# Gated cross-attention block: softmax division through a DRAM transposition, output projection one chunk later

**Profile.** The page is one execution under the profiler, slowest core; times in us unless marked ns, Lnnn a source line. Parts: engine busy times, 40 slices in busy tenths (PEclk is TensorE's granted clock), DMA queues, the critical chain, the costliest instruction groups (busy, mean ns, idle before and its releaser), DMA issues. The chain is left out here.

```text
span 424.0 us, 6680 instructions
## 1 busy us (share of the span) xinstructions
PE 383.4 (90%) x2230; PEld 208.1 (49%) x2230; DVE 303.2 (72%) x710; ACT 216.8 (51%) x393; POOL 89.5 (21%) x87
## 2 busy tenths in 40 slices
PE   1577789999999999999999999979999999999993
PEld 0344343554545534535545444355755656656552
DVE  4947838858769589488686785258787876976661
ACT  1267346556555565565565556657355454543530
POOL 8606037460330600601504000000110101101000
PEclk9997969999999999999999999999999999999999
DMA  7056659040120300400302200000010110110111
GB/s 214 5 138 156 176 169 344 5 125 0 45 82 2 113 15 2 125 0 15 112 0 68 60 2 2 2 0 2 0 53 0 49 49 0 49 49 0 51 49 53
DMA packets 28526, 25.25 MB, mean 60 GB/s; under 512 B 5888, under 2 KB 27968, under 8 KB 28496
## 3 DMA queue, kind: packets, MB, share of 16 engines
q1 hardware_dynamic: 28352, 24.76, 19.4%
q0 software_dynamic: 144, 0.12, 0.3%
HBM read 15.68 MB, written 9.02 MB: 58 GB/s over the span
## 5 line engine op out<-in xcount | busy, mean ns | idle before, releaser
L708 DVE TENSOR_REDUCE neg_max<-mx_bank 128x2 f32<-128x308 f32 x256 | 106.0, 471 | 18.3 <-PE mx_bank L821 17.3
L544 ACT ACTIVATE probs<-st_bank 128x512 f32<-128x512 f32 x160 | 88.8, 596 | 44.8 <-PE st_bank L838 43.7
L821 PE MATMUL mx_bank<-k_stack,q_stack 126*128 126x308 f16 x256 | 67.3, 304 | 4.3 <-DMA q_stack<-q_scratch 1.8
L131 POOL TENSOR_TENSOR var_eps<-mean_var,eps 128x4 f32<-128x4 f32 x16 | 3.4, 213 | 267.8 <-DVE mean_var L150 267.8
L1350 ACT ACTIVATE n_silu<-n_gate_bank 128x512 f32<-128x512 f32 x48 | 28.6, 596 | 58.5 <-PE n_gate_bank L1441 58.5
L821 PEld LDWEIGHTS mx_bank<-k_stack,q_stack 126*128 126x128 f16 x256 | 23.2, 98 | 59.0 <-DVE neg_max L708 43.0
L1401 DVE SCALAR_TENSOR_TENSOR n_hidden<-n_up_bank,n_silu 128x512 f32<-128x512 f32 x48 | 32.8, 684 | 26.4 <-PE n_up_bank L1441 26.2
L838 PE MATMUL st_bank<-q_stack,k_stack 128*128 128x512 f16 x128 | 45.5, 384 | 1.4 <-ACT probs L544 1.3
L1455 PE MATMUL n_down_bank<-w_d,n_h_hi 128*128 128x256 f16 x192 | 42.9, 273 | 0.9 <-DVE n_h_lo L1381 0.9
L1455 PE MATMUL n_down_bank<-w_d,n_h_lo 128*128 128x256 f16 x192 | 42.8, 273 | 0.0
L852 PE MATMUL pv_bank<-probs,v_main 128*32 128x512 f32 x256 | 34.1, 605 | 0.0
(11 more groups left out here) (124 smaller groups left out, 567.1 us busy)
## 6 DMA issues: line engine op xcount, KB each, us to landing
q_stack<-q_scratch SPq DMA_DIRECT2D x48, 128.0 KB, 2.7
out_dram<-x_sb SPq DMA_DIRECT2D x7, 512.0 KB, 2.9
x_sb<-in_x_dram SPq DMA_DIRECT2D x1, 2560.0 KB, 11.3
q_scratch<-q_hi SPq DMA_DIRECT2D x16, 128.0 KB, 1.7
q_scratch<-q_lo SPq DMA_DIRECT2D x16, 128.0 KB, 2.3
x_sb<-in_x_dram SPq DMA_DIRECT2D x3, 512.0 KB, 5.9
k_stack<-k_scratch SPq DMA_DIRECT2D x12, 77.0 KB, 3.1
wi_gu<-in_w_gate_t_dram SPq DMA_DIRECT2D x1, 768.0 KB, 12.8
```

Of the source, the lines that this page charges most:

```text
L544: act.activation(probs[:, g % 2, slot, :], st_bank[i % 2][:, :], ACT.Exp, scale=EXP_SCALE).then_inc(exp_done, 1)
L708: dve.tensor_reduce(neg_max[:, t, 2 * p:2 * p + 2], mx_bank[m % 3][:, 0:PAIR_KEYS].rearrange("q (r k) -> q r k", r=2), AX.X, ALU.max, nega ...
L821: pe.matmul(mx_bank[m % 3][:, 0:PAIR_KEYS].rearrange("q (r k) -> q r k", r=2), q_stack[0:MAX_ROW, n % 2, p, P * t:P * t + P], keys[0:MAX_R ...
```

**Old kernel.**

- time, median of 3 runs: 427.31 us (424.62 to 427.89)
- time of the profiled execution: 425.93 us
- its span in the profile: 424.0 us
- TensorE matmuls busy: 383.4 us (90%)
- TensorE weight loads busy: 208.1 us (49%)
- VectorE busy: 303.2 us (72%)
- ScalarE busy: 216.8 us (51%)
- GpSimd busy: 89.5 us (21%)
- DMA moved: 25.25 MB, mean 60 GB/s
- granted TensorE clock, mean: 0.981

**Task.**

```python
def cross_attention(q_input, kv_input, key_padding_mask, ...):   # 16 heads of 16
    q = q_input @ W_Q + b_Q
    k = kv_input @ W_K + b_K
    v = kv_input @ W_V + b_V
    ...
    sim = einsum('bhqd,bhkd->bhqk', q, k) / sqrt(D_H)
    sim = where(mask, neg_inf, sim)
    attn = softmax(sim, axis=-1)
    out = einsum('bhqk,bhkd->bhqd', attn, v)
    return out.reshape(B, LQ, D_MODEL) @ W_O + b_O
...
x = x + tanh(g_xattn[0]) * cross_attention(layernorm(x), ctx, mask, ...)
x = x + tanh(g_ffn[0]) * feed_forward(layernorm(x), ...)         # h = silu(gate) * up, hidden 768
```

**Modification.** The copied values of a group of four heads no longer go through TensorE. They are written to DRAM (`pv_scratch`) and read back as two tiles, numerators (`numer`) and denominators (`denom`), each with the 128 dimensions of eight heads on the partitions and the 512 queries along them; the denominator stands there 16 times per head. VectorE takes the reciprocal of a 128x512 tile in place, GpSimd multiplies into `att_t`, and there are two such halves per chunk. The output projection of chunk c-1 and its residual adds stand in iteration c, between the maxima; that of the last chunk stands at the end. The transposes of values and of attention, and the copies of the latter, are gone.

```diff
-    ou = a_sb("ou", [P, 2, CHUNK])
-    rec = a_sb("rec", [P, 2, TILES, 4])
-    att = a_sb("att", [P, TILES, DIM])
+    ou = a_sb("ou", [P, GROUPS, CHUNK])
+    pv_scratch = nc.dram_tensor("pv_scratch", (2, DT, 2 * HEADS // DT, DH, CHUNK), F32).ap()
+    numer = a_sb("numer", [P, DT, CHUNK])
+    denom = a_sb("denom", [P, DT, CHUNK])
...
+    DIVIDE_AT = 14
+    RESIDUAL_AT = (25, 30)
...
+            def store_values(c, g):
+                sp.wait_ge(pv_sb, GROUPS * c + g + 1)
+                at_least(sp, gathered[g // 2], 32 * (c - 1))
+                sp.dma_start(pv_scratch[c % 2, g // 2, 8 * (g % 2):8 * (g % 2) + 8].rearrange("j d n -> (j d) n"),
+                             ou[:, g, :]).then_inc(values_stored[g // 2], 16)
+
+            def gather_values(c, t):
+                sp.wait_ge(values_stored[t], 32 * (c + 1))
+                at_least(sp, att_done, DT * (c - 1) + t + 1)
+                heads = pv_scratch[c % 2, t].rearrange("(j e) d n -> e j d n", e=2)
+                for e, part in enumerate((numer, denom)):
+                    sp.dma_start(part[:, t, :], heads[e]).then_inc(gathered[t], 16)
...
-            for c in range(CHUNKS - 1):
-                stack_max(c + 1)
+            for c in range(CHUNKS):
+                store_values(c, 0)
+                store_values(c, 1)
+                gather_values(c, 0)
+                store_values(c, 2)
+                if c + 1 < CHUNKS:
+                    stack_max(c + 1)
+                store_values(c, 3)
                 if c + 2 < CHUNKS:
-                    stack_q(c + 2)
+                    bounce_q(c + 2, 0, 0)
+                    bounce_q(c + 2, 1, 0)
+                gather_values(c, 1)
+                if c + 2 < CHUNKS:
+                    bounce_q(c + 2, 0, 1)
+                    stack_half(c + 2, 0)
+                    bounce_q(c + 2, 1, 1)
+                    stack_half(c + 2, 1)
...
+            def quotient(c, t):
+                pool.wait_ge(rec_done, DT * c + t + 1)
+                at_least(pool, o_psum, 2 * c)
+                pool.tensor_tensor(att_t[:, t, :], numer[:, t, :], denom[:, t, :], ALU.mult).then_inc(att_done, 1)
...
             for n in range(3, CHUNKS):
+                if n > 3:
+                    quotient(n - 4, 1)
+                quotient(n - 3, 0)
                 prepare(n)
...
+            def divide(c, t):
+                dve.wait_ge(gathered[t], 32 * (c + 1))
+                dve.reciprocal(denom[:, t, :], denom[:, t, :]).then_inc(rec_done, 1)
...
                         for m in range(MX_STEPS[g - 1], MX_STEPS[g]):
+                            if m == DIVIDE_AT and c:
+                                divide(c - 1, 1)
                             max_tile(c + 1, m)
-                    if g >= 2:
-                        normalise(c, g - 2)
-                normalise(c, 2)
+                            if m in RESIDUAL_AT and c:
+                                residual(c - 1, RESIDUAL_AT.index(m))
...
                 if not last_chunk:
                     max_copy(c + 1)
+                divide(c, 0)
                 if c + 2 < CHUNKS:
                     for t in range(DT):
                         xt_low(c + 2, t)
...
             def q_project(n, t, ks=range(DT)):
                 pe.wait_ge(xt_hi_done, DT * n + DT)
                 pe.wait_ge(xt_lo_done, DT * n + DT)
+                at_least(pe, x1_done, 2 * (n - 3) + t + 1)
...
                     maxes(1)
-                    if g >= 2:
-                        at_least(pe, x1_done, 2 * c + g - 3)
-                        norm_transposes(c, g - 2)
+                    if g >= 2 and c:
+                        out_project(c - 1, g - 2)
                     maxes(MX)
...
                 if c + 2 < CHUNKS:
-                    pe.wait_ge(att_done, GROUPS * c + 3)
                     q_project(c + 2, 0)
                     scores(n, 0)
                     scores(n, 1)
-                    pe.wait_ge(at_sb, DT * c + 1)
                     q_project(c + 2, 1)
-                    norm_transposes(c, 3)
                     scores(n, 2)
                     scores(n, 3)
-                    pe.wait_ge(q_lo_done, DT * (c + 2) + 1)
-                    out_project(c, 0, 0)
                     scores(n, 4)
-                    att_transposes(c, 1)
-                    pe.wait_ge(q_lo_done, DT * (c + 2) + 2)
-                    out_project(c, 1, 0)
-                    out_project(c, 0, 1)
-                    out_project(c, 1, 1)
...
```

More of the change, by code:

```diff
@@ L304, in attention @@
     pv_sb = a_sem("pv_sb")
-    nt_psum = a_sem("nt_psum")
+    values_stored = [a_sem(f"values_stored{t}") for t in range(DT)]
+    gathered = [a_sem(f"gathered{t}") for t in range(DT)]
     rec_done = a_sem("rec_done")
     att_done = a_sem("att_done")
-    at_psum = a_sem("at_psum")
-    at_sb = a_sem("at_sb")
     o_psum = a_sem("o_psum")
@@ L318, in xt_banks @@
         return work if n == 1 else mx_bank[1:]
-    nt_bank = [work[0], work[1], work[0], mx_bank[1]]
     v_banks = [st_bank[0], st_bank[1]]
@@ L369, in stack_half @@
                                  ).then_inc(q_stacked[t], 16)
[L371 to L377, removed]
             def stack_max(n):
@@ L514, in _ @@
             for n in range(3, CHUNKS):
+                if n > 3:
+                    quotient(n - 4, 1)
+                quotient(n - 3, 0)
                 prepare(n)
+            quotient(CHUNKS - 4, 1)
+            quotient(CHUNKS - 3, 0)
             inverse_deviation(pool, CHUNKS, stats_done, pool_step, var_eps, mean_var, eps, minus_half, rstd)
             normalise_x(CHUNKS)
+            for c in range(CHUNKS - 3, CHUNKS - 1):
+                quotient(c, 1)
+                quotient(c + 1, 0)
+            quotient(CHUNKS - 1, 1)
         @block.scalar
@@ L548, in pv_copy @@
                 act.wait_ge(pv_psum, GROUPS * c + g + 1)
[L549 to L555, removed]
+                at_least(act, values_stored[g // 2], 32 * c)
+                act.copy(ou[:, g, :], pv_bank[:, :]).then_inc(pv_sb, 1)
             def prepare_q(n):
@@ L616, in _ @@
                         xt_copy(c + 2, t)
-                at_copy(c, 0)
                 pv_copy(c, GROUPS - 1)
@@ L630, in _ @@
                     exp_tile(c + 1, 3)
-                    at_copy(c, 1)
                     exp_tile(c + 1, 4)
                     continue
-                at_copy(c, 1)
                 if c + 1 < CHUNKS:
@@ L763, in _ @@
                         for m in range(MX_STEPS[g - 1], MX_STEPS[g]):
+                            if m == DIVIDE_AT and c:
+                                divide(c - 1, 1)
                             max_tile(c + 1, m)
-                    if g >= 2:
-                        normalise(c, g - 2)
-                normalise(c, 2)
+                            if m in RESIDUAL_AT and c:
+                                residual(c - 1, RESIDUAL_AT.index(m))
+                if last_chunk:
+                    divide(c - 1, 1)
+                    for u in range(2):
+                        residual(c - 1, u)
                 if not last_chunk:
                     max_copy(c + 1)
+                divide(c, 0)
                 if c + 2 < CHUNKS:
@@ L781, in _ @@
                     dve.tensor_scalar(narrow_flag[:], w_count[:], 0.0, None, ALU.is_equal).then_inc(narrow_set, 1)
-                normalise(c, 3)
                 if last_chunk:
@@ L787, in _ @@
                                                  ALU.mult, ALU.subtract).then_inc(next_lo_done, 1)
-                for u in range(2):
-                    residual(c, u)
+                    divide(c, 1)
+                    for u in range(2):
+                        residual(c, u)
         @block.tensor
@@ L858, in left_values, with out_project @@
                           probs[:, g % 2, 4, :], start=False, stop=True, skip_group_check=True).then_inc(pv_psum, 1)
[L860 to L880, removed]
+            def out_project(c, u):
+                at_least(pe, q_lo_done, DT * min(c + 2, CHUNKS - 1) + u + 1)
+                for k in range(DT):
+                    pe.wait_ge(att_done, DT * c + k + 1)
+                    for i in range(2):
+                        q0 = P * (2 * u + i)
+                        last = pe.matmul(work[u][:, DIM * i:DIM * i + DIM], att_t[:, k, q0:q0 + P], wo[:, k, :],
+                                         start=(k == 0 and i == 0), stop=bool(k), skip_group_check=True)
+                last.then_inc(o_psum, 1)
             def v_project(b, parts=(0, 1)):
@@ L994, in _ @@
                     maxes(1)
-                    if g >= 2:
-                        at_least(pe, x1_done, 2 * c + g - 3)
-                        norm_transposes(c, g - 2)
+                    if g >= 2 and c:
+                        out_project(c - 1, g - 2)
                     maxes(MX)
-                pe.wait_ge(att_done, GROUPS * c + 1)
-                norm_transposes(c, 2)
                 main_values(c, GROUPS - 1)
@@ L1007, in _ @@
```

(19 more changed lines are left out.)

**Effect.** The kernel now needs 25.6% more time.

The changed kernel takes 536.06 us (median of 4 runs, 535.43 to 537.14) against 427.5 us before: 1.256 times as long, 95% interval 1.250 to 1.262. The profiled execution took 537.14 us, its span is 535.5 us. TensorE's busy time rose from 383.4 to 409.8 us although 192 of its matmuls are gone; its mean granted clock fell from 0.981 to 0.867. VectorE went from 303.2 to 335.5 us, and the DMA from 25.25 to 42.00 MB.

A forecast was written before the change was run, and what follows sets the result against it. The bound was the loop of each 512-query chunk, 29.35 us, not a busy share. Added: 8.1 us in each of five chunks (40), 4 in the first, none in the seventh, about 6 at the end; 427 + 50 = 477, predicted 476, range 444 to 498.

The forecast's parts named there:

- the forecast's prices: Per middle chunk: 3.9 us among the maxima, 3.2 us ahead of the low halves, about 1 us of read-back, 8.1 us together.
- The reciprocal: On VectorE, 512 elements per partition at 5.9 ns each: 3.2 us, against 0.69 us for a plain 128x512 operation.
- The rival in which it would stream in 0.69 us: Reciprocal as fast as other operations, queries early, 2.7 us of transposes saved per chunk: about 412 us; faster by over 1%: 0.08.
- The one ahead of the low halves of x: Second reciprocal of a chunk, before the low halves that the query projection waits for: +3.2 us.
- The stretch of the maxima: Between the maxima: one reciprocal and two residual adds of 0.69 us, less an old normalisation of about 0.7 us: +3.9 us.
- the seventh iteration: The seventh chunk adds nothing, because it makes no more queries.
- The transfers: Reading 512 KB back in the queue between the query stores: about +1 us per chunk.
- the saved matmuls buy little: Moving transposes and output projection out of the 9.4 us before the stacked queries empties a stretch the transfers set anyway.
- The end: After the last chunk, store, read, reciprocal and product of the last half stand bare: about 6 us.

**Why the prediction was right in kind and wrong in size.**

The forecast was slower, 476 us with a range of 444 to 498; measured were 536 us. The kernel lost 108.6 us, not about 50. From one copy of the maxima, which closes a chunk's maxima on VectorE, to the next, each of six chunks lost 14.8 to 16.9 us, 15.7 us on average; the forecast's prices make 8.1 us.

**Main cause.** The largest part are the two reciprocals per chunk over a 128x512 tile, at places where the next step waits for VectorE. With a multiplication in their place the changed kernel took 489.2 us, 46.9 us less; put alone into the old kernel they cost 40.5 us. Most of the rest comes from the order of work around the query transfers: the output projection moved away from the wait that it used to fill, and the read-back of the values went into the queue ahead of the queries. With the reciprocals out, moving the projection back behind the query projections gave 14.6 us (489.2 to 474.5), and issuing the read-back behind the stacked queries gave 28.6 us more (445.9). The last 18.3 us are mostly the end, 13.9 us. These parts hold in this order: the projection moved back alone, with the reciprocals in, gave 21.0 us, and the read-back was not moved alone.

**The reciprocal: right.** A line through 249 ns for 16 elements and 154 ns for a small operation gave 3.2 us; the trace has 3.34 us, against 0.42 us for the multiplication on the same tile. The rival in which it would stream in 0.69 us fell with that. The one ahead of the low halves of x, priced at 3.2 us, put the query projection 2.7 us later, 5.2 instead of 2.5 us behind the copy of the maxima. The Trainium skill, page "VectorE: DVE Perf Modes", section "First, the fixed hardware budget", says that the reciprocal is an iterative divide with a repeat count of 8; the trace shows that it takes 8 times as long as the multiplication, and no run shows the repeat count itself.

**The stretch of the maxima: the step that failed.** The prediction added VectorE's own operations there, a reciprocal and two adds less an old normalisation, 3.9 us, and took TensorE's moved output projection as free beside them. From the first maximum (the first matmul of a chunk's maxima) to the copy of the maxima the stretch grew by 8.5 us, from 17.5 to 26.0 us on average (26.2 us in the chunk shown). The two engines share three PSUM banks of maxima and run their programs in order, so they hold each other up: TensorE stood 2.35 us during the reciprocal, then VectorE stood 2.70 us during an output projection of 3.25 us, which ran at a granted clock of 0.58 (the next one took 1.92 us at 1.00). A sum for one engine is no bound where two hand each other buffers. With the projection and its adds moved out again and the reciprocals left in, the stretch was about 21 us; with the reciprocals out and the projection left in, it was still 21.5 to 23.0 us. So the projection with its adds, priced at no more than the 1.4 us of the adds, costs about 5 us per chunk, the lower clock included. The sum also put nothing down for the seventh iteration, because it makes no more queries; but a reciprocal and two adds stand among its maxima too (330.97, 342.60 and 346.36 us in the trace), by the prediction's own price 3.9 us more.

**The transfers: mis-sized.** "About +1 us" for the read-back in the queue was about 3.6 us: with the reciprocals out and the projection moved back, the first maximum came 12.2 us after the query projection with the read-back ahead of the stacked queries, and 8.6 us with it behind them. The prediction also said that the saved matmuls buy little, because the transfers set that stretch anyway. The outcome was right: with reciprocals, projection and read-back all out of the way, 24 matmuls fewer per chunk still gave 29.0 us, against 28.7 us before. The reason is not shown: the 9.4 us that it read stand in the only one of six old chunks in which the first maximum waited for the queries, the other five took 8.7 us without a wait, and in that last run four of six did not wait either.

**The clock: left out.** The sum had every matmul at the old speed. In the old chunk the granted clock was 1.00, in the new ones 0.81 to 0.85: after the wait of 3.48 us the query projection's matmuls started 0.43 us apart, the lower of the two levels (1.2 GHz), against 0.215 us before, the upper one (2.4 GHz). The changed kernel with extra matmuls in its waits ran at 0.96 to 1.00 and took 514.4 us, 21.6 us less. The Trainium skill, page "TensorE: Matmul & The Clock Gate", section "What's actually happening", says "the default state is throttled, and activity releases the throttle"; the run with the extra matmuls agrees. The 21.6 us are no further part beside the ones above: with the reciprocals out, the projection behind the query projections and the read-back behind the stacked queries, the clock was 1.00 in five of six chunks without any extra matmul, so the runs that took waits away took much of the clock's cost away with them.

**The end: mis-sized.** "About 6 us" was 13.9 us. From the last copy of values to the last add the chain of store, read, reciprocal, product and projection took 18.3 us instead of 6.4 us, which is 11.9 us of it: 5.4 us from the first read's issue to the reciprocal, 3.35 us of reciprocal, 1.26 us of product, and a last stretch of projection of 4.8 us, at a granted clock of 0.60.

**What to carry to other kernels.**

Price a change by the loop from one hand-over to the next, and in a stretch where two engines exchange a few buffers add what either of them gets in the way of the other; a busy share of 72% told nothing about slack at the two places used here. Before moving work off a wait, ask what else fills that wait, and put transfers that nobody needs soon behind those that are waited for: with the reciprocals out and the projection moved back, one line of order in the queue was worth 28.6 us. Divide where there are few denominators: 16 elements per partition took 0.25 us, the same values repeated over 512 took 3.34 us.

**What the runs showed of the hardware.**

- Waits of TensorE cost more than their length: the changed kernel with 246 extra matmuls in its waits was 21.6 us faster than without, the granted clock being 0.96 to 1.00 instead of 0.81 to 0.85.
- The old kernel with two reciprocals per chunk added had TensorE wait 2.35 and 3.09 us for VectorE in each chunk, and five of its six chunks ran at a granted clock of 0.91 to 0.95 instead of 1.00.
- A reciprocal of 128x512 32-bit elements took 3.34 us, a multiplication by a constant of the same tile 0.42 us, a product of two such tiles on GpSimd 1.26 us.
- With two reads of 256 KB issued ahead of the reads of the stacked queries, on the same queue, the first matmul that needs these started 3.6 us later (12.2 against 8.6 us after the query projection), 2.7 us of it behind their issue, while the DMA share of the chunk was only 0.34 to 0.37.
